# Two v pieces beside the turns of tiles 2 and 3, and a last FFN tile summed in PSUM

**Profiler page.** How to read it: one execution, slowest core, us unless ns; L and a number is a source line. 1 busy time by engine, 2 the same in 40 slices (tenths; PEclk the granted TensorE clock), 3 DMA queues, 4 the chain that set the end, 5 groups by cost and what they waited for, 6 DMA issues and landing times.

```text
span 364.0 us, 8505 instructions; the slowest of 8 cores (362.3 to 364.0 us)
## 1 busy us (share of the span) xinstructions
PE 341.4 (94%) x2748; PEld 164.8 (45%) x2792; DVE 245.8 (68%) x436; ACT 192.3 (53%) x373; POOL 199.1 (55%) x150
## 2 busy tenths in 40 slices
PE   4598899998999999999999999999999999999995
PEld 3455644444444444444444444444444444445442
DVE  3977587487544876684496867685396564685886
ACT  1885355545743664489233655479332658444450
POOL 6596169935211786669600786759700565930392
PEclk9999999999999999999999999999999999999999
DMA  7999999999646322316616292313607221324147
GB/s 172 281 219 161 136 150 168 129 179 139 160 67 224 71 55 52 59 32 74 100 20 241 45 181 53 73 32 59 115 2 259 39 51 32 74 43 176 31 90 287
DMA packets 79371, 41.23 MB, mean 113 GB/s; under 512 B 60384, under 2 KB 74976, under 8 KB 79328
## 3 DMA queue, kind: packets, MB, share of 16 engines
q1 hardware_dynamic: 64688, 32.03, 40.8%
q0 software_dynamic: 14496, 8.39, 18.8%
q10 hardware_dynamic: 144, 0.26, 0.2%
HBM read 25.99 MB, written 8.39 MB: 94 GB/s over the span
## 4 chain that ended last, share of the span: by engine, by line
PE 87%; DVE 4%; issue 3%; DMA 2%; ACT 1%; POOL 1%; DVEq 0%; SPq 0%; ACTq 0%; POOLq 0%
PE D L370 21%; PE D L422 15%; PE D L392 15%; PE D L411 15%; PE D L403 14%; DMA x_sb<-x_in 2%; PE D L530 1%; PE PVt L443 1%; PE SS L443 1%; DVE x_sb L832 1%; PE PVt L489 1%; POOL stage L1022 1%; PE PVt L455 1%; DVE bn L797 1%; PE PVt L502 1%
## 5 line engine op out<-in xcount | busy, mean ns | idle before, releaser
L1022 POOL TENSOR_SCALAR stage<-x_sb,negm,rstd 128x1024 bf16<-128x1024 f32 x39 | 46.7, 1197 | 76.5 <-ACT rstd L651 75.1
L1027 POOL TENSOR_TENSOR x_sb<-x_sb,bias_sb 128x1024 f32<-128x1024 f32 x32 | 75.3, 2353 | 21.4 <-ACT stage L672 17.3
L1042 POOL TENSOR_TENSOR P<-P,smr 128x512 bf16<-128x512 bf16 x32 | 33.4, 1043 | 50.8 <-DVE smr L921 50.8
L422 PE MATMUL D<-wv,ln2t 128*128 128x512 bf16 x249 | 59.0, 379 | 0.7 <-issue 0.5
L403 PE MATMUL D<-ln2t,wqk 128*128 128x512 bf16 x232 | 56.1, 379 | 0.6 <-issue 0.2
L411 PE MATMUL D<-ln2t,wqk 128*128 128x512 bf16 x232 | 55.2, 380 | 1.3 <-issue 1.3
L392 PE MATMUL D<-wo,qT 128*128 128x512 bf16 x248 | 54.8, 379 | 1.3 <-issue 0.8
L636 ACT ACTIVATE junk<-x_sb,negm 128x1024 bf16<-128x1024 f32 x28 | 32.2, 1149 | 20.4 <-DVE negm L813 20.4
L743 ACT CAST kT<-D 128x512 bf16<-128x512 f32 x32 | 18.8, 586 | 40.9 <-PE D L411 39.7
L392 PEld LDWEIGHTS D<-wo,qT 128*128 128x128 bf16 x256 | 24.8, 98 | 29.9 <-issue 0.2
L422 PEld LDWEIGHTS D<-wv,ln2t 128*128 128x128 bf16 x256 | 24.8, 98 | 29.4
(11 more groups left out here) (119 smaller groups left out, 464.7 us busy)
## 6 DMA issues: line engine op xcount, KB each, us to landing
x_sb<-x_in SPq DMA_DIRECT2D x16, 512.0 KB, 7.9
y_out<-x_sb SPq DMA_DIRECT2D x15, 512.0 KB, 3.2
wqk<-w_qk POOLq DMA_DIRECT2D x4, 1024.0 KB, 25.1
wv<-w_v POOLq DMA_DIRECT2D x2, 1024.0 KB, 30.9
wo<-w_out POOLq DMA_DIRECT2D x4, 512.0 KB, 22.1
bias_sb<-bias_in SPq DMA_DIRECT2D x1, 512.0 KB, 11.5
PT<-P SPq DMA_TRANSPOSE x32, 2.5
lnf<-stage SPq DMA_TRANSPOSE x28, 3.1
```

The costliest lines, as they stand in the source:

```text
L422: mm = te.matmul(bank(d), ln2t[:, i, i4 * 128:i4 * 128 + 128], wv[:, i, half * 512:half * 512 + 512], start=i == 0, stop=i == 7)
L1022: g.tensor_scalar(stage[:, k % 3, :], xs(t), negm[:, m:m + 1], rstd[:, m:m + 1], ADD, MULT).then_inc(s_n[which], 1)
L1027: g.tensor_tensor(xs(t), xs(t), bias_sb[:], ADD).then_inc(s_b1 if which == "n1" else s_b3, 1)
L1042: g.tensor_tensor(p3, p3, smr[:, u % 2].unsqueeze(2).broadcast_to((128, 8, 64)), MULT).then_inc(s_pn, 1)
```

**Starting point.**

| what | value |
|---|---|
| time before, median of 3 (lowest to highest) | 367.46 us (365.17 to 368.06) |
| time of the profiled execution | 365.52 us |
| span of the slowest core (core 4), of all cores | 364.0 us, 362.3 to 364.0 us |
| TensorE (PE) busy | 341.4 us, 94% |
| VectorE (DVE) busy | 245.8 us, 68% |
| GpSimd (POOL) busy | 199.1 us, 55% |
| ScalarE (ACT) busy | 192.3 us, 53% |
| share of PE in the chain that ended last | 87% |
| granted TensorE clock of core 4 | 1.000 |
| mean busy share of the DMA engines, first nine of 40 slices | 7 tenths, then 9 tenths or more |
| second v load, issue plus time to landing, cores 1 and 4 | 34.8 + 31.1 us and 36.5 + 32.1 us |

**Reference program.**

```python
x = x + 0.5 * ffn(layernorm(x))
x = x + attention(layernorm(x))
x = x + 0.5 * ffn(layernorm(x))

# ffn: complex linear layer; W_real and W_imag (512 x 512) are unfolded from small factors
x_real, x_imag = split(x, 2)
out_real = x_real @ W_real.T - x_imag @ W_imag.T + bias_real
out_imag = x_real @ W_imag.T + x_imag @ W_real.T + bias_imag

# attention: 16 heads of 64, chunks of 64 rows
qkv = x @ W_qkv
attn = softmax(mask(q @ k.T * scale))            # inside a chunk
cross = sigmoid(q @ cumsum(chunk_mean(k)) * scale)
out = attn @ v + 0.5 * cross * cumsum(chunk_mean(v))
return out @ W_out
```

**Change tried.** In block 0 the prologue's half pieces of q1 and k1 (over tiles 0 and 1) are taken out. The first two v pieces of the block, which read tiles 0 and 1 alone, take their places: v0 ahead of the turns of tiles 2 and 3 and v1 behind them. q1 and k1 are then whole pieces, and v pieces 2 to 5 follow after q/k steps 2, 3, 5 and 6. The order of bank use and of the evictions follows the new order.

In the last FFN tile TensorE adds the s product to r in r's bank and once more to i in i's bank; the i part is cut in two of 256 columns. VectorE adds three parts to x, and each is stored on its own.

```diff
+V_AT = [{2: 2, 3: 3, 5: 4, 6: 5}] + [{f: f - 2 for f in range(2, 8)} for _b in range(1, NB)]
+
 for _b in range(NB):
+    if _b == 0:
+        PIECES += [("v", 0, 0), ("v", 0, 1)]
     for _f in range(8):
         PIECES += [("q", _b, _f), ("k", _b, _f)]
-        if _f >= 2:
-            PIECES += [("v", _b, _f - 2)]
+        if _f in V_AT[_b]:
+            PIECES += [("v", _b, V_AT[_b][_f])]
...
+LAST = ("f2", NT - 1)
+PIECES[-3:] = [LAST + (w,) for w in ("r", "i", "i2")]
...
-       ("S", 2), ("L", 0), ("F", 3), ("L", 1), ("S", 3), ("q", 0), ("k", 0), ("q", 1), ("L", 2),
-       ("L", 3), ("k", 1)]
+       ("S", 2), ("L", 0), ("F", 3), ("L", 1), ("S", 3), ("q", 0), ("k", 0), ("v", 0), ("L", 2),
+       ("L", 3), ("v", 1)]
...
+            def last_tile(kind, t):
+
+                lhs = lnf[:, RING_AT[kind, t] % RING]
+                cols = {"r": slice(0, 512), "i": slice(0, 256), "i2": slice(256, 512)}
+                for what in ("r", "i", "i2"):
+                    d, c = (kind, t, what), cols[what]
+                    empty_bank(d)
+                    w, at = (ws, 4) if what == "r" else (wd, 0)
+                    for i in range(4):
+                        te.matmul(bank(d)[:, c], lhs[:, at + i, :], w[:, i, c], start=i == 0,
+                                  stop=False, skip_group_check=True)
+                    if what == "r":
+                        te.wait_ge(s_xp, XP_AT[kind, t])
+                    for i in range(4):
+                        mm = te.matmul(bank(d)[:, c], lhs[:, 8 + i, :], wr[:, i, c], start=False,
+                                       stop=i == 3, skip_group_check=True)
+                    mm.then_inc(s_piece, 1)
...
+                if what == "v":
+                    v_piece(0, t)
+                    continue
...
                 if b == 0:
                     qk_half("q", 0, 1)
                     qk_half("k", 0, 1)
-                    qk_half("q", 1, 1)
-                    scores(0, 0)
-                    qk_half("k", 1, 1)
                 else:
                     q_piece(b, 0)
                     k_piece(b, 0)
                 for f in range(1, 8):
-                    if b > 0 or f > 1:
-                        q_piece(b, f)
-                        scores(b, f - 1)
-                        k_piece(b, f)
-                    if f >= 2:
-                        v_piece(b, f - 2)
+                    q_piece(b, f)
+                    scores(b, f - 1)
+                    k_piece(b, f)
+                    if f in V_AT[b]:
+                        v_piece(b, V_AT[b][f])
...
+                if b == 0:
+                    evict_v(0)
+                    evict_v(1)
...
+            def add_last():
+
+                kind, t = LAST
+                v.wait_ge(s_b3, t + 1)
+                for what, c, o in (("r", slice(0, 512), 0), ("i", slice(512, 768), 0),
+                                   ("i2", slice(768, 1024), 256)):
+                    d = LAST + (what,)
+                    v.wait_ge(s_piece, PIECE_AT[d] + 1)
+                    v.tensor_tensor(xs(t)[:, c], bank(d)[:, o:o + c.stop - c.start], xs(t)[:, c],
+                                    ADD).then_inc(s_last, 1)
```

More of the change, by code:

```diff
@@ L84 @@
             ADDED["w", _d[1]] = _ad
+    elif _d[:2] == LAST:
+        continue
     elif _d[2] == "r":
@@ L371, in ffn_piece @@
                 mm.then_inc(s_piece, 1)
+            def last_tile(kind, t):
[14 more added lines that the diff above has]
+                    mm.then_inc(s_piece, 1)
             def ffn_tile(kind, t):
                 wait_turned(kind, t)
+                if (kind, t) == LAST:
+                    last_tile(kind, t)
+                    return
                 ffn_piece(kind, t, "r")
@@ L745, in _ @@
                         exp_unit(f - 1)
-                    if f >= 2:
-                        evict_v(f - 2)
+                    if f in V_AT[b]:
+                        evict_v(V_AT[b][f])
                     if 1 <= f < 7:
@@ L789, in _ @@
             sc.wait_ge(s_last, 2)
-            sc.dma_start(out=y_out[1920:2048, 512:1024], in_=xs(15)[:, 512:1024]).then_inc(s_y[15], 16)
+            sc.dma_start(out=y_out[1920:2048, 512:768], in_=xs(15)[:, 512:768]).then_inc(s_y[15], 16)
         @block.vector
@@ L848, in add_both @@
                     mean_of("n2", t)
-                elif t < NT - 1:
+                else:
                     v.tensor_tensor(x2, both, x2, ADD).then_inc(s_add, 1)
-                else:
-                    for h in range(2):
-                        v.tensor_tensor(x2[:, h], bank(d), x2[:, h], ADD).then_inc(s_last, 1)
+            def add_last():
[7 more added lines that the diff above has]
+                                    ADD).then_inc(s_last, 1)
             def add_out(t):
@@ L995, in _ @@
                 for kind, t in FFN_D[b]:
+                    if (kind, t) == LAST:
+                        add_last()
+                        continue
                     add_parts(kind, t)
@@ L1185, in _ @@
             sync.dma_start(out=y_out[1920:2048, 0:512], in_=xs(15)[:, 0:512]).then_inc(s_y[15], 16)
+            sync.wait_ge(s_last, 3)
+            sync.dma_start(out=y_out[1920:2048, 768:1024], in_=xs(15)[:, 768:1024]).then_inc(s_y[15], 16)
             for t in range(NT):
-                sync.wait_ge(s_y[t], 16 if t < NT - 1 else 32)
+                sync.wait_ge(s_y[t], 16 if t < NT - 1 else 48)
     return nc
```

**Forecast.** The prediction took TensorE's own order of work to set the time, with 87% of the chain of waits on it. Its terms, +0.2 + 2.2 - 0.5 = +1.9 us, gave 369.3 us, range 365.8 to 371.4.

**After the run.** Run time went up by 0.51%.

The changed kernel takes 368.5 us (median; 366.98 us for the kernel before on the same chip). The ratio is 1.0051, with a 95% interval of 1.0033 to 1.0069: half a per cent slower, 1.9 us. The two medians are 1.5 us apart, since they take in a few executions in which one die ran at a lower clock; the ratio leaves these out, and it is the ratio that is meant from here on. The profiled execution took 368.63 us. In both the cores differ among themselves, so rows of more than one core are needed.

A forecast was written before the change was run, and what follows sets the result against it.

The forecast's parts named there:

- The turns: Start of block 0: first v piece waits for its weights until 36.1 us, the turns slip, about +0.2 us.
- the 1.1 us forecast: Start of block 0: gain of up to 1.1 us, said to be eaten as the turns slip.
- The 0.25 us of work: Start of block 0: two whole v pieces in place of four half pieces cost TensorE 0.25 us less work.
- The fifth v piece: Block 0: due at about 65.7 us, its load landing at 68.6; stall up to 2.9 us, counted as +2.2 us.
- The end: Last tile: TensorE ends about 1 us later, but smaller adds follow; last store at 361.1 instead of 361.6 us, -0.5 us.
- The sum: Whole kernel: +0.2 + 2.2 - 0.5 = +1.9 us, 369.3 us; chance of within 1% 0.76.

**Why the prediction was right on the sum, and where it missed.**

**The main cause.** The new order wants both v loads before they have landed. With the three v pieces concerned (the first, second and fifth) reading other weights that were there, and the waits for the loads moved to the third and sixth piece, where none was seen, the kernel took 363.94 us against 367.24 us for the changed kernel on the same chip: 3.3 us. So without those waits the change would have been 0.7% faster than the kernel before; with them it is 0.5% slower. The second cause is the missing v piece ahead of the last scores. Putting it back, with the waits for the loads left as they are, made the mean core 1.4 us faster and the time 0.9982 of the kernel before instead of 1.0051. The slowest core carries whatever is worst on it, so the two gains can't simply be added, and no run has both.

**The turns, forecast +0.2 us: right in its reason, near in its size.** The prediction said that the first v piece, placed ahead of the turns, would wait for a load landing at 36.1 us and eat the gain. It waited 1.94 us and started at 36.09 us on the slowest core, and the first 16 pieces took 33.33 us against 33.45, so -0.1 us. Without the wait they took 31.6 us, so 1.85 us was to be had, not the 1.1 us forecast. The kernel before also has waits of up to 1.2 us for a q/k load at its third q piece, which the new order reaches later. The 0.25 us of work that the prediction saves by whole pieces isn't there: 2.78 us for three half pieces includes the last 0.2 us, in which the next rows overlap. Two half pieces in a row took 1.74 us (40.44 to 42.18 us on the slowest core), as much as one whole piece, 1.73 us.

**The fifth v piece, forecast +2.2 us: right as to place and for the worst cores, too high as a mean, and a part was missing.** The idle time was 2.17 us on the slowest core and 2.53 us on the next. On the mean core it was 1.5 us, as the cores that had been held up longest at the first v piece didn't wait at the fifth. What the prediction didn't see is the low clock that can follow an idle TensorE. On those two cores the granted clock between 67 and 72 us was 0.66, a mix of the full 2.4 GHz and the half level of 1.2, and the stretch to the next scores took 1.5 to 1.7 us longer than without, 0.4 us on the mean core. Matmuls of 512 columns start every 0.42 us at the low level (four in 1.68 us) and every 0.216 us at the full one (eight in 1.73 us). The Trainium skill, page "TensorE: Matmul & The Clock Gate", section "Wait — 56ns, not 53.3ns?", gives 426.7 and 215.7 ns for the same; the trace agrees.

**Not forecast: the last scores.** The prediction took the order of q, k and v as a matter of loads. It left out that v pieces also lie between a k piece and the scores that need its eviction. With the sixth v piece moved up to step 6, nothing was left to cover the last k's eviction: the last scores waited 1.04 us for ScalarE, and P·V started another 0.4 us later. With that piece one step later both were gone, and the mean core was 1.4 us faster, relative to the kernel before on each chip.

**Not forecast: a stop that went away.** The kernel before stops inside P·V (the product of the attention weights with v) at the end of block 0: 1.44 us on the core that the prediction read, and up to 3.08 us, with low clock behind it, in the run with the last tile's change alone. In the new order the stop was on no core. In the profiled executions that gives back 0.9 us on the mean core. It is no wait that the program asks for, as it stands in the middle of a group of products. On all twelve cores where it was seen it ends 1.4 to 1.7 us after a 16 KB load of program code. That the stop is TensorE's own code coming late, and that the new order shifts it to a harmless place, is likely, but no run shows it. It isn't that TensorE gets there later: with the three v pieces freed it got there earlier (86.8 us on one core, against 87.8 us in the kernel before), and didn't stop. This and the last scores' wait are what the sum missed, -0.9 and +1.4 us, and they largely cancel.

**The end, forecast -0.5 us: right in size, in part for the reason given.** On the mean core of the profiled executions 7.27 us became 6.67 us from the last tile's first product to the end, and with the last tile alone changed the mean core was 0.5 us faster. The prediction had the last store leave 0.5 us sooner. With the last tile alone changed it did (4.24 us after the tile's first product instead of 4.70). In the changed kernel it left only 0.24 us sooner, as TensorE there waits some 0.2 us for GpSimd's sum of the halves. The other 0.36 us lie between that store and the end; that they come from the store being half as large is likely and not shown. The kernel's time didn't show the gain (1.0009, 0.9988 to 1.0030): the slowest core of that run was one with a long stop in P·V.

**The sum.** Forecast +1.9 us; measured 1.0051, 1.9 us. The agreement is better than its terms deserve, and in part luck. Term by term the mean core of the two profiled executions had -0.1 at the turns, +1.9 at the fifth v piece with its low clock, +1.4 at the last scores, -0.9 at the stop in P·V and -0.6 at the end, 1.7 us in all, where the forecast had 0.2, 2.2 and -0.5. And on the second chip the same change cost the mean core only 0.5 us, while the slowest core, by which the time goes, lost 1.6 us.

**What to carry to other kernels.**

Before a piece of work is moved forward into an idle stretch, look up when each of its inputs lands: the idle of an in-order engine is only worth filling with work that is ready, and everything behind an early piece (here the turns) inherits its wait. Ask of each piece moved away what it was covering, an eviction or a transfer, and leave something in its place. With a metric that goes by the slowest of eight cores, a wait for a load is priced by the worst core, 3.8 us here, not by the mean one, 2.2 us.

**What the runs showed of the hardware.**

The clock fell behind some waits and not behind others of the same length. In the changed kernel's profile, idle times of 2.17 and 2.53 us ahead of the fifth v piece were followed by low clock (0.66 granted over the 5 us from 67 us), and so were two of 2.26 and 2.36 us ahead of the first (0.70 and 0.66 over 5 us), but one of 2.30 us there was not (1.00). With the fifth piece freed from its load, 3.29 us of idle on core 6 left the first v piece at its usual pace, while 1.98 us on core 7 was followed by 2.66 us for a piece of 1.89. So the same wait may cost once or nearly twice, and the cores drift apart. The slowest core stood 2.5 us above the mean one in the changed kernel and 0.9 us with the three v pieces freed; how much of that is the clock and how much the waits themselves is not separated.

An engine can stop with no wait of the program behind it. TensorE stood still between the 20th and the 21st of 32 products for 0.61 to 1.44 us on five cores of the kernel before, and for 0.63 to 3.08 us on seven cores of the run with the last tile's change alone. Each time it went on 1.4 to 1.7 us after a 16 KB load on the DMA queue for instructions had ended. The profile calls such a stop "issue".

A load of 1,024 KB for v, issued by GpSimd, took 28 to 35 us to land in all the profiles, with the core's DMA engines nine tenths busy up to about 80 us. The Trainium skill, page "DMA: Bandwidth & Descriptors", section "Measured (HBM→SBUF, 128 partitions, SWDGE, issued from GpSimd)", has 6.15 us of transfer for 1 MB. That is a transfer measured by itself, and no run here shows it; for when a piece may start, the measured landing decides.
